# An attention and mixture kernel: its two hardware loops written out as straight code

## What was changed

Both loops become Python loops that are run when the program is built: every engine's program holds all 16 units and all 8 blocks, with constants in all waits and addresses. TensorE's wait for all seven banks at the loop's edge goes, and the handing out of banks runs on from batch to batch (`section` now tells batches apart) in place of one plan for the loop's body. The order of the work within a unit and a block stays, and so do the work and the other waits. SyncE's load of the next batch's input gets a constant address.

```diff
-        def batches(eng, slots):
-
-            slots(0, 0, 0, ROT, first=True)
-            with eng.Fori(0, B - 1) as b:
+        def batches(slots):
+
+            for b in range(B):
                 for g in range(GROUPS):
-                    slots(b, g, ROT if g == 0 else 0, NSTEP)
-                slots(b + 1, 0, 0, ROT)
-            for g in range(GROUPS):
-                slots(B - 1, g, ROT if g == 0 else 0, NSTEP)
+                    slots(b, g)
...
         def section(b, g):
 
-            return (b if isinstance(b, int) else "loop", g)
+            return b, g
...
                     if e in QKV_AT and n3:
                         qkv_round(n + 3, g3, QKV_AT[e], where)
-                if hi == ROT:
-                    for i in range(BANKS):
-                        free(i)
...
-        def blocks(eng, slots):
-
-            slots(0, 0, 0, FROT)
-            with eng.Fori(0, NB // 2 - 1) as pair:
-                slots(2 * pair, 0, FROT, FC)
-                slots(2 * pair + 1, 1, 0, FC)
-                slots(2 * pair + 2, 0, 0, FROT)
-            slots(NB - 2, 0, FROT, FC)
-            slots(NB - 1, 1, 0, FC)
+        def blocks(slots):
+
+            for k in range(NB):
+                slots(k, k % 2, 0, FC)
             slots(NB, 0, 0, FROT)
```

More of the change, by code:

```diff
@@ L99 @@
 X_ROUNDS = EC * QB
-ROT = 4
 P_RING = 4
@@ L204, in attention @@
         block = ctx.enter_context(nc.Block())
-        def batches(eng, slots):
-            slots(0, 0, 0, ROT, first=True)
-            with eng.Fori(0, B - 1) as b:
+        def batches(slots):
+            for b in range(B):
                 for g in range(GROUPS):
-                    slots(b, g, ROT if g == 0 else 0, NSTEP)
-                slots(b + 1, 0, 0, ROT)
-            for g in range(GROUPS):
-                slots(B - 1, g, ROT if g == 0 else 0, NSTEP)
+                    slots(b, g)
         def next_units(b, g):
-            last = isinstance(b, int) and b == B - 1
-            return [not last or g + i < GROUPS for i in (1, 2, 3)]
+            return [b * GROUPS + g + i < UNITS for i in (1, 2, 3)]
         def ends(b, g, back=0):
-            return isinstance(b, int) and b * GROUPS + g == UNITS - 1 - back
+            return b * GROUPS + g == UNITS - 1 - back
         def section(b, g):
-            return (b if isinstance(b, int) else "loop", g)
+            return b, g
         def bank(where, use, i):
@@ L260, in split_turned @@
             eng.wait_ge(affine, QB * n + half + 1)
-            if not (isinstance(n, int) and n == 0):
+            if n:
                 eng.wait_ge(spilled[half], SPILL_INC * n)
@@ L310, in store_maxima, with slots @@
                         max_t[2 * h * KPB:2 * (h + 1) * KPB, qb, :].bitcast(F32)).then_inc(max_rows[qb], 16)
-            def slots(b, g, lo, hi, first=False):
+            def slots(b, g):
+                first = b == g == 0
                 n = b * GROUPS + g
                 n1, n2, _ = next_units(b, g)
-                for e in range(lo, hi):
-                    if e == ROT and g == 0 and not isinstance(b, int):
+                for e in range(NSTEP):
+                    if e == 4 and g == 0 and b < B - 1:
                         sp.wait_ge(x_turned, X_ROUNDS * (b + 1))
                         sp.dma_start(x_in[:].rearrange("p (h t) e -> p h t e", h=QB),
-                                     x[bass.ds(QB * b + QB, QB)].rearrange("h p t e -> p h t e")
+                                     x[QB * b + QB:QB * b + 2 * QB].rearrange("h p t e -> p h t e")
                                      ).then_inc(x_loaded, 16)
-                    if e == ROT and g == 0 and isinstance(b, int) and b == B - 1:
+                    if e == 4 and g == 0 and b == B - 1:
                         sp.wait_ge(x_turned, X_ROUNDS * B)
@@ L355, in _ @@
             store_maxima(0, 0, 0)
-            batches(sp, slots)
+            batches(slots)
         @block.tensor
@@ L527, in slots @@
                 g1, g2, g3 = (g + 1) % GROUPS, (g + 2) % GROUPS, (g + 3) % GROUPS
-                turns_x = g == 1 and not (isinstance(b, int) and b == B - 1)
+                turns_x = g == 1 and b < B - 1
                 where = section(b, g)
-                for e in range(lo, hi):
+                for e in range(NSTEP):
                     maxes = list(max_pairs_of_step(e)) if n1 else []
@@ L593, in _ @@
                     max_round(0, 0, ("prologue", 0))
-            batches(pe, slots)
+            batches(slots)
             for e in range(NSTEP - LAG, NSTEP):
@@ L621, in store_qkv @@
                 act.wait_ge(qkv_ready, QKV_ROUNDS * n + r + 1)
-                if r == 0 and not (isinstance(n, int) and n == 0):
+                if r == 0 and n:
                     act.wait_ge(scaled, n)
@@ L670, in slots @@
                 g1, g2, g3 = (g + 1) % GROUPS, (g + 2) % GROUPS, (g + 3) % GROUPS
-                more = not (isinstance(b, int) and b == B - 1)
+                more = b < B - 1
                 turns_x = g == 1 and more
                 where = section(b, g)
-                for e in range(lo, hi):
+                for e in range(NSTEP):
                     for i in range(len(step_pairs(e))):
@@ L728, in _ @@
             store_max(0, 0, ("prologue", 0))
-            batches(act, slots)
+            batches(slots)
             store_u(UNITS - 1, 1)
@@ L826, in _ @@
             split_max(0, 0)
-            batches(pool, slots)
+            batches(slots)
         @block.vector
@@ L840, in tiles_of @@
             def tiles_of(b):
-                return BT if isinstance(b, int) and b == B else TT
+                return BT if b == B else TT
             def x_stats(b, tiles):
@@ L846, in x_stats @@
                     dve.wait_ge(block_x1_done, 2)
-                elif tiles[0] == 0 and not (isinstance(b, int) and b == 0):
+                elif tiles[0] == 0 and b:
                     dve.wait_ge(x_loaded, 16 * (b + 1))
@@ L911, in reduce_pair @@
                     dve.wait_ge(max_scores[parity], NMAX * n + m + 1)
-                    if parity == 0 and m in (0, NMAX0) and not (isinstance(n, int) and n == 0):
+                    if parity == 0 and m in (0, NMAX0) and n:
                         dve.wait_ge(max_lo, QB * (n - 1) + qb + 1)
@@ L1016, in _ @@
             merge_max(0)
-            batches(dve, slots)
+            batches(slots)
             normalise(UNITS - 1, B - 1, GROUPS - 1, 1, "end")
@@ L1114, in starts @@
         def starts(n):
-            return isinstance(n, int) and n == 0
-        def blocks(eng, slots):
-            slots(0, 0, 0, FROT)
-            with eng.Fori(0, NB // 2 - 1) as pair:
-                slots(2 * pair, 0, FROT, FC)
-                slots(2 * pair + 1, 1, 0, FC)
-                slots(2 * pair + 2, 0, 0, FROT)
-            slots(NB - 2, 0, FROT, FC)
-            slots(NB - 1, 1, 0, FC)
+            return n == 0
+        def blocks(slots):
+            for k in range(NB):
+                slots(k, k % 2, 0, FC)
             slots(NB, 0, 0, FROT)
         def exists(k, i, back=0):
-            return not isinstance(k, int) or 0 <= FC * k + i - back < FC * NB
+            return 0 <= FC * k + i - back < FC * NB
         @block.sync
@@ L1170, in _ @@
             load_x(1)
-            blocks(sp, slots)
+            blocks(slots)
             sp.wait_ge(stored, 2 * 16 * (NB + 1))
@@ L1232, in inner @@
                 step = FC * k + i
-                if not (isinstance(k, int) and step < 2):
+                if step >= 2:
                     pe.wait_ge(h2_done, step - 1)
@@ L1301, in _ @@
             pe.wait_ge(w_lo_done["w_out"], 1)
-            blocks(pe, slots)
+            blocks(slots)
         @block.scalar
@@ L1389, in _ @@
             act.wait_ge(bias_loaded, 3 * 16)
-            blocks(act, slots)
+            blocks(slots)
         @block.gpsimd
@@ L1420, in keep_x1 @@
                 pool.wait_ge(x1_done, 2 * (n + 1))
-                if not (isinstance(n, int) and n < 2):
+                if n >= 2:
                     pool.wait_ge(y_done, 2 * (n - 1))
@@ L1448, in _ @@
             mask_xa(0)
-            blocks(pool, slots)
+            blocks(slots)
         @block.vector
@@ L1608, in _ @@
             s_lo(0, 0)
-            blocks(dve, slots)
+            blocks(slots)
 def block_kernel(nc, spill, x, w_qkv, affine_in, w_attn, b_attn, w_in, b_in, w_out, b_out, w_xa, b_gate, w_b, y):
```

## The computation

```python
x = x + attn(_layernorm(x), ...)
x = x + ffn(_layernorm(x), ...)

def attn(x):                                  # N=4, L=1024, 16 heads x 16
    q, k, v = (heads(x @ W.T) for W in (Wq, Wk, Wv))
    q, k = _layernorm(q, gq, bq), _layernorm(k, gk, bk)
    s = where(tril, einsum('nhld,nhmd->nhlm', q, k), -1e30)
    return merge(softmax(s) @ v) @ Wo.T + bo

def ffn(h):                                   # 8 experts, top 2
    scores = softmax(h @ gate_w.T + gate_b)
    top_v, top_i = top_k(scores, 2)
    for e in range(8):
        gate = (top_i == e).sum(-1) * top_v.sum(-1)
        inter = h @ wi.T + bi + (h @ A[e].T) @ B[e].T
        out += gate * (relu(inter) @ wo.T + bo)
```

## Baseline

| | |
|---|---|
| time, median of 3 runs (lowest to highest) | 1024.6 us (1023.56 to 1032.15) |
| profiled execution, its span | 1034.77 us, 1033.0 us |
| mean granted TensorE clock | 0.941 |
| PE busy | 923.3 us (89%) |
| DVE, ACT, POOL busy | 682.8, 564.4, 353.6 us |
| instruction queues | 0.92 MB and 0.35 MB |

### One profiled run, no edit

How to read it: one execution, slowest core, us unless ns; L and a number is a source line. 1 busy time by engine, 2 the same in 40 slices (tenths; PEclk the granted TensorE clock), 3 DMA queues, 4 the chain that set the end, 5 groups by cost and what they waited for, 6 DMA issues and landing times. The chain is left out here.

```text
span 1033.0 us, 21589 instructions
## 1 busy us (share of the span) xinstructions
PE 923.3 (89%) x7072; PEld 640.1 (62%) x7072; DVE 682.8 (66%) x1412; ACT 564.4 (55%) x1208; POOL 353.6 (34%) x413
## 2 busy tenths in 40 slices
PE   1679899997899997899989998879999999999996
PEld 1645555554555554555555543468888988889885
DVE  7487977766978776968775866364656466565542
ACT  2316567665567665666755756734444444444453
POOL 5204324333334522333431431222433424334232
PEclk9867999998999998999996989969999999999999
DMA  1371432452443353253254250040011010110000
GB/s 71 83 163 56 112 92 49 110 125 62 106 99 73 80 133 96 65 124 90 45 137 93 62 116 2 20 151 21 1 62 62 0 61 0 61 61 0 22 21 22
DMA packets 37203, 72.48 MB, mean 70 GB/s; under 512 B 5488, under 2 KB 6896, under 8 KB 36848
## 3 DMA queue, kind: packets, MB, share of 16 engines
q1 hardware_dynamic: 37104, 71.21, 27.0%
HBM read 37.64 MB, written 29.36 MB: 65 GB/s over the span
## 5 line engine op out<-in xcount | busy, mean ns | idle before, releaser
L915 DVE TENSOR_REDUCE maxima<-ring 128x1 f32<-128x512 f32 (+3 forms) x640 | 368.3, 629 | 121.9 <-PE ring L441 69.5
L662 ACT ACTIVATE prob<-ring 128x512 f32<-128x512 f32 (+2 forms) x640 | 306.6, 565 | 141.3 <-PE ring L471 140.6
L796 POOL TENSOR_SCALAR_AFFINE_SELECT prob<-prob 128x512 f32<-128x512 f32 x128 | 81.7, 639 | 312.2 <-ACT prob L662 312.1
L431 PE MATMUL ring<-k_t,q_t 48*128 48x512 f32 (+3 forms) x768 | 149.8, 414 | 33.9 <-ACT prob L662 19.9
L471 PE MATMUL ring<-q_t,k_t 64*128 64x512 f32 (+3 forms) x768 | 154.0, 427 | 18.2 <-issue 10.9
L1433 POOL TENSOR_TENSOR h<-h 128x512 f32<-128x512 f32 x64 | 83.0, 1297 | 215.0 <-ACT h L1355 215.0
L489 PE MATMUL u_ps<-prob,v_one 128*32 128x512 f32 (+3 forms) x1536 | 153.3, 518 | 1.0 <-ACT u_sb L647 0.5
L1559 DVE TENSOR_TENSOR h_lo<-h,h_hi 128x512 fp32r<-128x512 f32 x64 | 54.5, 851 | 125.2 <-ACT h_hi L1362 125.2
L431 PEld LDWEIGHTS ring<-k_t,q_t 48*128 48x128 f32 x768 | 75.4, 200 | 85.5 <-ACT prob L662 54.5
L471 PEld LDWEIGHTS ring<-q_t,k_t 64*128 64x128 f32 x768 | 70.9, 194 | 77.4 <-issue 40.1
L1351 ACT ACTIVATE h<-h_ps,bias_in 128x512 f32<-128x512 f32 x64 | 44.0, 688 | 107.4 <-PE h_ps L1249 107.4
(11 more groups left out here) (178 smaller groups left out, 1727.7 us busy)
## 6 DMA issues: line engine op xcount, KB each, us to landing
spill_dram<-turned_hi SPq DMA_DIRECT2D x64, 256.0 KB, 3.5
q_t<-spill_dram SPq DMA_DIRECT2D x64, 192.0 KB, 3.8
k_t<-spill_dram SPq DMA_DIRECT2D x64, 192.0 KB, 4.4
spill_dram<-turned_lo SPq DMA_DIRECT2D x64, 128.0 KB, 3.3
y_dram<-y_sb SPq DMA_DIRECT2D x16, 256.0 KB, 2.0
a_in<-attn SPq DMA_DIRECT2D x7, 512.0 KB, 3.2
f_x_in<-x_dram SPq DMA_DIRECT2D x7, 512.0 KB, 3.9
x_work<-x_dram SPq DMA_DIRECT2D x3, 1024.0 KB, 5.0
```

Of the source, the lines that this page charges most:

```text
L431: last = nc.tensor.matmul(to[parity][:, i * w:(i + 1) * w], q_t[rows, g % 2, slab, qt * P:(qt + 1) * P], k_t[rows, g % 2, slab, k0:k0 + w] ...
L662: nc.scalar.activation(prob[:, e % P_RING, parity, s0:s1, 0:w], bank(where, "scores", 2 * pair + parity)[:, 0:(s1 - s0) * w].rearrange("p ...
L796: nc.gpsimd.affine_select(out=tile, in_=tile, compare_op=ALU.is_ge, fill=0.0, base=0, pattern=[[0, HG], [1, P]], channel_multiplier=-1).th ...
L915: nc.vector.tensor_reduce(maxima[qb][:, slot - KPB * qb, h0:h0 + 2 * many - 1:2], bank(where, "max", 2 * m + parity)[:, 0:many * w].rearra ...
```

## Measured

New time over old: 0.9911, so faster.

| | before | after |
|---|---|---|
| median of 12 runs (lowest to highest) | 1023.76 us (1019.16 to 1032.42) | 1016.32 us (1014.44 to 1018.58) |
| ratio, 95% interval | | 0.9911 (0.9885 to 0.9937) |
| profiled execution, its span | 1034.77 us, 1033.0 us | 1015.55 us, 1013.8 us |
| mean granted TensorE clock | 0.941 | 0.960 |

By the ratio the kernel gained 9.1 us (6.4 to 11.8; the two medians lie 7.4 us apart); 22 were forecast. The two profiled executions differ by 19.2 us, since the one of before was 11 us above the median of its kernel.

The account below looks back on a forecast made before the run. The prediction took TensorE to bound the attention and subtracted the three edges' 22.6 us from 1024.6 us, giving about 1002 us, 8 times in 10 between 992 and 1014; faster by over 1% had 0.86.

Parts of the forecast that it names:

- an edge costs what units 4, 8 and 12 last beyond the others: Attention loop's edges: against 34.7 us a unit, the three cost 7.9 + 6.6 + 8.1 = 22.6 us, which the change removes.
- constant counts shorten issue gaps by 0 to 3 us: Attention units: constant counts may shorten some issue gaps, though most idle time is waiting for exponentials; 0 to 3 us gained.
- the other engines' instruction streams are worth little: Attention: TensorE sets the time, so what the change takes from other engines' instruction streams gains little.
- The idle time of TensorE that the step started from: Attention unit away from edges: TensorE busy 33.07 of about 34.7 us, 1.6 us idle, mostly waiting for exponentials.
- The cause given for the edge: Unit 4: 5.3 us unexplained TensorE stop, then slow clock; unit 12: 1.76 us stop from the seven-bank wait, then slow clock.
- the FFN gives nothing: FFN loop: no gain, as routing products stand 42.85 us apart across an edge and 42.98 us without one.
- units 4 and 8 keep 1 us for their statistics on VectorE: Attention units 4 and 8: extra statistics stay on VectorE and may hold back 1 us each.
- fetching straight code costs nothing: Whole kernel: added code is fetched as it runs; no cost taken, as straight end units show no long stop.
- stops of 5 us as the way to the other side: Units 4, 8, 12 and three FFN blocks: fetch stops, slow clock, about 1040 us; slower by over 1% given 0.05.

## Afterwards

### Why the prediction was wrong in size, though not in direction

The forecast was 1002 us (992 to 1014), a gain of 22 us; the kernel took 1016.3 us, a gain of 9.1 us (6.4 to 11.8). A unit is one of the 16 like stretches of the attention, an edge the place where its loop goes back (units 4 and 8) or ends (unit 12), and a plain unit one with neither an edge nor extra input work. TensorE's granted clock stands at full (2.4 GHz) or half (1.2 GHz).

**The main cause of the outcome.** Two amounts work against each other. Without the attention loop's three edges some 15.9 us went, in an execution of the kernel before near its usual time. But the straight code made each unit of the loop longer, from a mean of 34.69 to 35.22 us in six plain units, which is 6.3 us over twelve. 15.9 - 6.3 = 9.6 us. That this comes so near to 9.1 is in part luck: the two executions it is read from have spans of 1019.9 and 1013.8 us, only 6.1 us apart, as the one after held more half clock in units 9 and 14 (41.98 us against 40.36 in unit 5, and 36.89 against 35.71 before). That the second amount is the order of waits was shown by changing that order: with the late waits of ScalarE and TensorE put on the working instruction itself (and 73 of TensorE's 820 semaphore instructions, doubles, left out), the straight kernel took 1005.9 us, ratio 0.9812 (0.9773 to 0.9851), and the plain units 34.65 us.

**The step that an edge costs what units 4, 8 and 12 last beyond the others (7.9 + 6.6 + 8.1 = 22.6 us), taken off the median of 1024.6 us: mis-sized.** The trace was of an execution of 1034.8 us, 10 us above that median, and the edges were a part of why. In an execution of 1021.6 us the same units gave 15.9 us. The stops were nearly the same (5.4, 5.1 and 1.8 us against 5.3, 5.6 and 1.8); the time at half clock behind them was 17.1 us against 34.1. In these two executions, then, the stop belongs to the kernel and the length of the slow stretch to the execution. The time of the profiled execution stood beside the median in the table, and that was the hint.

**The step that constant counts shorten issue gaps by 0 to 3 us (left out of the sum): wrong in sign.** In place of a gain the units grew, by the 6.3 us above. Only the instructions that go were counted (TensorE ran 1314 register instructions before, none after), not what they did: 618 of them carried a wait. In straight code a second wait gets a semaphore instruction, 820 on TensorE against 252, and the wait written last in the source was the one put there, often the one that ends last. An exponential then began 97 ns behind its scores in place of 36, a matmul 144 ns behind its exponential in place of 53. The scores wait for banks, the banks for exponentials and these for scores. That the delays lie on the path that sets the pace is shown by taking them away: turning ScalarE's two waits round gave back 0.2 us of a unit, turning TensorE's as well 0.3 us more. So the first of these also answers the step that the other engines' instruction streams are worth little: ScalarE's alone held 2.5 us over twelve units. The idle time of TensorE that the step started from was misread as well: 33.07 us busy are those of a window of 35 us; in the unit of 34.65 us it is 32.72, and 1.9 us are idle, not 1.6.

**The cause given for the edge, at the jumps a stop that no engine explains, at the exit the wait for all seven banks, and behind each the slow clock: right as far as it went.** The wait for all seven banks, put back alone into the straight code, made the three units 1.4 to 3.0 us longer and the kernel 1019.2 us. Its stops were 1.6 to 1.8 us. Of the stops of 5.1 to 5.6 us at the two jumps the other part is TensorE's jump itself, 3.3 to 3.8 us in the records, which the prediction had left unexplained.

**That the FFN gives nothing: right.** It took 364.2 us before and 363.8 us after. Its jump cost 0.22 to 0.24 us on TensorE, with no transfer of instructions in it.

**That units 4 and 8 keep 1 us for their statistics on VectorE: not seen.** They last 35.18 and 35.17 us, as the plain units do.

**That fetching straight code costs nothing, with stops of 5 us as the way to the other side: right in the execution traced.** The straight kernel's waits show one stop of TensorE without a cause, of 0.9 us, and that was there before.

### What to carry to other kernels

Before a cost read from one profiled execution is taken off a median, set the two times side by side; what a variable clock adds behind a stop is best read from a second execution. When a loop is written out, count not only the instructions that vanish but the waits they carried, and write the wait that ends last so that it lands on the working instruction itself. Here a hardware loop whose body was moved in once cost next to nothing, and one that was fetched anew at each turn some 3.5 us of TensorE at each jump.

### What was not expected of the hardware

- A wait that ends last and stands on a semaphore instruction of its own cost the work behind it 61 ns on ScalarE (97 against 36) and 91 ns on TensorE (144 against 53).
- A taken branch of TensorE cost 3.3 to 3.8 us in the attention and 0.22 to 0.24 us in the FFN, one not taken 0.08 us. Two transfers of instructions stand at each of the costly ones, one inside it and one just behind. The Trainium skill, "Runtime: NRT & Kernel Launch", section "Instruction fetch mechanics", says that a taken branch whose target is outside the current window of two code pages stops the engine for a fetch: the attention's trace agrees. The FFN's trace shows a longer stretch held, and there the measurement decides: its body of two blocks is 1095 instructions of TensorE, some four transfers' worth (the straight kernel's 14967 came in 58), and it went round for 190 us without one transfer on that queue. The attention's body has 2894.
- TensorE's clock fell to half behind stops of 1.8 and of 5 us alike, for different lengths in two executions of the same program; with the wait for all banks put back alone it fell behind one of three stops of 1.6 to 1.8 us. Why the lengths differ stays open. In the straight kernel with ordered waits TensorE also stopped once for 2.4 us, up to 577 us, without a cause that the profile shows; its cause is open.
